# The tail of a transformer block in eight groups, the residual added by TensorE

**Profile.** The page is one execution under the profiler, slowest core; times in us unless marked ns, Lnnn a source line. Parts: engine busy times, 40 slices in busy tenths (PEclk is TensorE's granted clock), DMA queues, the critical chain, the costliest instruction groups (busy, mean ns, idle before and its releaser), DMA issues.

```text
span 550.2 us, 11400 instructions
## 1 busy us (share of the span) xinstructions
PE 438.9 (80%) x3772; PEld 330.6 (60%) x3772; DVE 350.0 (64%) x807; ACT 224.5 (41%) x487; POOL 299.3 (54%) x317
## 2 busy tenths in 40 slices
PE   0649999910739999999999999898898898888514
PEld 0527786800627777777777776666665676666313
DVE  3862247898974667777777777566566666666335
ACT  0753321669003444444444444444443444434201
POOL 7000002300037777777777777777777777777710
PEclk9959989755767999999999999999999999999955
DMA  8450010301525544554454454444444444458167
GB/s 185 98 124 1 2 53 1 154 25 81 243 71 184 185 168 157 177 169 164 166 170 168 167 171 168 166 132 160 167 130 164 147 150 166 161 135 248 53 239 226
DMA packets 47370, 78.35 MB, mean 142 GB/s; under 512 B 21040, under 2 KB 30256, under 8 KB 46960
## 3 DMA queue, kind: packets, MB, share of 16 engines
q1 hardware_dynamic: 38000, 63.33, 32.7%
q0 software_dynamic: 9344, 14.69, 11.5%
HBM read 22.81 MB, written 13.30 MB: 66 GB/s over the span
## 4 chain that ended last, share of the span: by engine, by line
PE 44%; POOL 25%; DVE 10%; issue 10%; DMA 5%; ACT 5%; SPq 0%; POOLq 0%; DVEq 0%; ACTq 0%
PE ps L1092 16%; POOL y_rows_of_picks L446 13%; POOL loop_mem L440 11%; PE ps L1105 9%; ACT arena L528 3%; PE ps L1071 3%; PE ps L983 3%; PE ps L1006 3%; DMA loop_mem<-token_rows,gather_idx 2%; PE ps L1095 2%; PE ps L970 2%; PE ps L971 1%; PE ps L1077 1%; DMA arena<-x_dram 1%; DVE g_mat L756 1%
## 5 line engine op out<-in xcount | busy, mean ns | idle before, releaser
L440 POOL DMA_INDIRECT loop_mem<-token_rows,gather_idx x142 | 139.6, 983 | 90.2 <-DVE gather_idx L795 47.2
L1092 PE MATMUL ps<-x_tile,w_ring 64*128 64x256 f32 x1420 | 174.7, 390 | 0.0
L446 POOL DMA_INDIRECT y_rows_of_picks<-loop_mem,scatter_idx x142 | 140.4, 989 | 43.3 <-issue 40.8
L827 DVE TENSOR_TENSOR a_mat<-loop_mem,ps 128x512 f32<-128x512 f32 x142 | 97.7, 688 | 97.8 <-ACT loop_mem L543 91.0
L1092 PEld LDWEIGHTS ps<-x_tile,w_ring 64*128 64x128 f32 x1420 | 132.8, 189 | 40.3 <-issue 27.2
L543 ACT ACTIVATE loop_mem<-ps 128x512 f32<-128x512 f32 x142 | 84.8, 597 | 98.3 <-PE ps L1092 98.3
L1105 PE MATMUL ps<-a_mat,w_ring 128*64 128x256 f32 x852 | 107.6, 388 | 0.0
L553 ACT COPY y_both<-ps 128x256 f32<-128x256 f32 x71 | 26.4, 372 | 119.3 <-PE ps L1105 119.3
L1105 PEld LDWEIGHTS ps<-a_mat,w_ring 128*64 128x64 f32 x852 | 54.8, 136 | 32.4 <-issue 11.0
L428 POOL TENSOR_TENSOR g_mat<-a_mat,stat 128x1024 f32<-128x1024 f32 x4 | 7.6, 1902 | 87.3 <-DVE stat L666 87.3
L1071 PE MATMUL ps<-ident,loop_mem 128*128 128x128 f32 x142 | 31.1, 302 | 26.5 <-DMA loop_mem<-token_rows,gather_idx 26.4
(11 more groups left out here) (168 smaller groups left out, 465.0 us busy)
## 6 DMA issues: line engine op xcount, KB each, us to landing
w_ring<-w_all SPq DMA_DIRECT2D x71, 384.0 KB
w_ring<-w_all SPq DMA_DIRECT2D x71, 192.0 KB
token_rows<-arena SPq DMA_DIRECT2D x1, 4352.0 KB, 11.8
loop_mem<-L_ffn_w_dram SPq DMA_DIRECT2D x16, 160.0 KB
loop_mem<-token_rows,gather_idx POOLq DMA_INDIRECT x142
y_rows_of_picks<-loop_mem,scatter_idx POOLq DMA_INDIRECT x142
arena<-x_dram SPq DMA_DIRECT2D x4, 512.0 KB, 8.3
x_rows<-a_mat SPq DMA_DIRECT2D x1, 2048.0 KB, 7.8
```

The source lines that it names most:

```text
L440: g.indirect_dma_start(x_rows[j][:, q, :], None, rows_dram, bass.IndirectOffsetOnAxis(ap=gather_idx[:, t, q:q + 1], axis=0)).then_inc(m_x[ ...
L446: g.indirect_dma_start(y_dram, bass.IndirectOffsetOnAxis(ap=scatter_idx[:, t, q:q + 1], axis=0), y_rows[j][:, q * C:(q + 1) * C], None).th ...
L827: v.tensor_tensor(h, silu_buf[p], ps[:, 2 * p + 1, :], ALU.mult).then_inc(m_hd, 1)
L1092: ins = t_.matmul(ps[:, bank, c % 2 * TILE:(c % 2 + 1) * TILE], w13_ring[j % RING][k, c * P:(c + 1) * P], x_tile[j % RING][k, :], start=Tr ...
```

**Timings so far.**

| what | us |
|---|---|
| median of 3 runs | 552.22 |
| the profiled execution, device time | 552.29 |
| its span, first to last instruction | 550.2 |
| TensorE (matmul) busy in the span | 438.9 |
| VectorE busy | 350.0 |
| GpSimd busy | 299.3 |
| ScalarE busy | 224.5 |
| last scatter landed, at | 526.4 |
| first load of picks issued, at | 526.6 |

**Task.**

```python
def reference(x, ...):                       # x: 2 x 64 x 64 x 64, float32
    x = x + _L0_conv_ref(_ln_c(x), Wa, ba, Wb, bb, Wg, bg, Wo, bo)
    t = _to_tokens(x)                        # 8192 tokens of 64 channels
    t = t + _L0_ffn_ref(_ln_t(t), router_w, w1, w2, w3)
    x = _from_tokens(t, x)
    return x

def _L0_ffn_ref(x, router_w, w1, w2, w3):    # E = 8 experts, H = 682 hidden
    probs = softmax(flat @ router_w.T)
    topk_probs, topk_idx = top_k(probs, 2)   # normalized to gates
    h = silu(einsum('nc,ehc->neh', flat, w1)) * einsum('nc,ehc->neh', flat, w3)
    y = einsum('neh,ech->nec', h, w2)
    return einsum('ne,nec->nc', gates, y)
```

**Modification.** The tail is cut into eight groups of eight rows. SyncE loads the first pick and ScalarE's queue the second. TensorE first writes the transposed residual into all eight PSUM banks with matmuls against the identity; VectorE adds only the two picks; TensorE accumulates the transposed sum onto the residual; ScalarE alone copies out. SyncE stores three times 16 rows and then twice eight rows (each in two transfers).

```diff
@@ -289,6 +288,14 @@
 
         def span(buf, g):
             return buf[:, 8 * g:8 * g + 8, :].rearrange("p h c -> p (h c)")
+
+        def all_scattered(eng):
+            for j in range(UNROLL):
+                eng.wait_ge(m_sc[j], (ROUNDS if j < LAST else ROUNDS - 1) * NQ * 16)
+
+        def load_picks(eng, k, n):
+            y_v = y_dram[k * N:(k + 1) * N, :].rearrange("(p h) c -> p h c", p=P)
+            eng.dma_start(span(y_in[k], n), y_v[:, 8 * n:8 * n + 8, :].rearrange("p h c -> p (h c)")).then_inc(s_yin[n], 16)
 
         def per_row(i):
             return stat[:, i, :]
@@ -379,20 +386,22 @@
             sp.dma_start(x1_back.rearrange("p h c -> p (h c)"), x1_dram.rearrange("(p h) c -> p (h c)", p=P)).then_inc(s_x1bk, 16)
 
 
-            for j in range(UNROLL):
-                sp.wait_ge(m_sc[j], (ROUNDS if j < LAST else ROUNDS - 1) * NQ * 16)
-            for q in range(4):
-                for k in range(K):
-                    y_v = y_dram[k * N:(k + 1) * N, :].rearrange("(p h) c -> p h c", p=P)
-                    sp.dma_start(group(y_in[k], q), group(y_v, q)).then_inc(s_yin[q], 16)
-            for q in range(4):
-                sp.wait_ge(s_oc_a, q + 1)
-                sp.wait_ge(s_oc_v, q + 1)
+            all_scattered(sp)
+            for n in range(8):
+                load_picks(sp, 0, n)
+
+            def store_rows(n0, n1):
+                sp.wait_ge(s_oc, n1)
                 for half in range(2):
-                    r0 = half * HH + q * 8
-                    sp.dma_start(out[:, :, r0:r0 + 8, :].rearrange("b c h w -> c b (h w)"),
-                                 y_out[half * C:(half + 1) * C, :, q * 8:q * 8 + 8, :].rearrange("c b h w -> c b (h w)")).then_inc(s_out, 16)
-            sp.wait_ge(s_out, 4 * 2 * 16)
+                    r0, r1 = half * HH + 4 * n0, half * HH + 4 * n1
+                    sp.dma_start(out[:, :, r0:r1, :].rearrange("b c h w -> c b (h w)"),
+                                 y_out[half * C:(half + 1) * C, :, 4 * n0:4 * n1, :].rearrange("c b h w -> c b (h w)")).then_inc(s_out, 16)
+
+            for q in range(3):
+                store_rows(2 * q, 2 * q + 2)
+            store_rows(6, 7)
+            store_rows(7, 8)
+            sp.wait_ge(s_out, 5 * 2 * 16)
 
         @block.gpsimd
         def _(pool):
@@ -568,10 +577,13 @@
             y_copy(ROUNDS - 1, LAST, False)
 
 
-            for q in range(4):
-                act.wait_ge(s_ot, 2 * q + 1)
-                a.copy(y_out[:, :, 8 * q:8 * q + 4, :].rearrange("p b h w -> p h b w"),
-                       ps[:, (2 * q) % 4, :].rearrange("p (h b w) -> p h b w", h=4, b=B)).then_inc(s_oc_a, 1)
+            all_scattered(act)
+            for n in range(8):
+                load_picks(act, 1, n)
+            for n in range(8):
+                act.wait_ge(s_ot, n + 1)
+                a.copy(y_out[:, :, 4 * n:4 * n + 4, :].rearrange("p b h w -> p h b w"),
+                       ps[:, n, :].rearrange("p (h b w) -> p h b w", h=4, b=B)).then_inc(s_oc, 1)
 
         @block.vector
         def _(dve):
@@ -885,20 +897,9 @@
                 gated_rows(ROUNDS - 1, j, False)
 
 
-            def add_picks(q):
-                dve.wait_ge(s_yin[q], 32)
-                if q == 0:
-                    dve.wait_ge(s_x1bk, 16)
-                link(v.tensor_tensor(group(y_in[0], q), group(y_in[0], q), group(y_in[1], q), ALU.add))
-                v.tensor_tensor(group(y_in[0], q), group(y_in[0], q), group(x1_back, q), ALU.add).then_inc(s_sum, 1)
-
-            add_picks(0)
-            for q in range(4):
-                if q + 1 < 4:
-                    add_picks(q + 1)
-                dve.wait_ge(s_ot, 2 * q + 2)
-                v.tensor_copy(y_out[:, :, 8 * q + 4:8 * q + 8, :].rearrange("p b h w -> p h b w"),
-                              ps[:, (2 * q + 1) % 4, :].rearrange("p (h b w) -> p h b w", h=4, b=B)).then_inc(s_oc_v, 1)
+            for n in range(8):
+                dve.wait_ge(s_yin[n], 32)
+                v.tensor_tensor(span(y_in[0], n), span(y_in[0], n), span(y_in[1], n), ALU.add).then_inc(s_sum, 1)
 
         @block.tensor
         def _(pe):
@@ -1142,18 +1143,22 @@
             y_back(ROUNDS - 1, LAST + 1)
 
 
+            def back_to_channels(src, n, first):
+                for i in range(4):
+                    ins = t_.matmul(ps[:, n, i * P:(i + 1) * P], src[:, 8 * n + 2 * i:8 * n + 2 * i + 2, :].rearrange("p h c -> p (h c)"),
+                                    ident[:, :], start=first and i == 0, stop=not first and i == 3)
+                return ins
+
+            pe.wait_ge(s_x1bk, 16)
             for n in range(8):
-                if n % 2 == 0:
-                    pe.wait_ge(s_sum, n // 2 + 1)
-                if n >= 4:
-                    if n % 2 == 0:
-                        pe.wait_ge(s_oc_a, n // 2 - 1)
-                    else:
-                        pe.wait_ge(s_oc_v, n // 2 - 1)
-                for i in range(4):
-                    src = y_in[0][:, 8 * n + 2 * i:8 * n + 2 * i + 2, :].rearrange("p h c -> p (h c)")
-                    ins = t_.transpose(ps[:, n % 4, i * P:(i + 1) * P], src, ident[:, :])
-                ins.then_inc(s_ot, 1)
+                if n == 6:
+                    pe.wait_ge(m_ys, NT)
+                elif n == 7:
+                    pe.wait_ge(m_ya, NT)
+                back_to_channels(x1_back, n, True)
+            for n in range(8):
+                pe.wait_ge(s_sum, n + 1)
+                back_to_channels(y_in[0], n, False).then_inc(s_ot, 1)
 
 
 # ---- launch: one core; inputs and output as the reference has them ----
```

More of the change, by code:

```diff
@@ L263, in metaformer_kernel @@
         m_tz = sem("tail_zeroed")
-        s_yin = [sem(f"picks_loaded{q}") for q in range(4)]
+        s_yin = [sem(f"picks_loaded{n}") for n in range(8)]
         s_sum = sem("picks_summed")
         s_ot = sem("out_transposed")
-        s_oc_a = sem("out_copied_by_act")
-        s_oc_v = sem("out_copied_by_dve")
+        s_oc = sem("out_copied")
         s_out = sem("out_stored")
```

**Estimate beforehand.** It took the DMA's loads and stores to bound the tail: 18.1 us from 528 to 546.1 us, plus about 0.6 and 0.7 us, given as a span of about 547.2 us, 3.0 us less. Predicted time: 549.2 us, range 547.0 to 551.0.

**Effect.** The kernel now needs 0.55% less time.

The median went from 552.15 us to 548.76 us (16 runs of each). The ratio of the fast runs, which leaves out two slow ones before and one after, is 0.9945, with a 95% interval of 0.9931 to 0.9959, or 3.0 us less (2.3 to 3.8 us). In the profiled executions the span went from 550.2 to 546.4 us. Of these 3.8 us, 1.0 us lies ahead of the tail: the first load of picks is issued at 526.59 us before and at 525.57 us after.

A forecast was written before the change was run, and what follows sets the result against it.

The forecast's parts named there:

- VectorE left the path: In the tail: VectorE's adds halve and its copies go, so the chain behind the transfers no longer sets the pace.
- the smaller last stores: At the tail's end: 1 KB rows of the last stores, with 2 KB pieces in the loads, cost about 0.6 us more.
- what is left afterwards: In the tail: only the DMA's own work remains, loads and stores in one unbroken run of 18.1 us from 528 us.
- The 0.7 us to close: At the end of the span: 0.7 us added after the DMA's loads and stores and the 0.6 us for small pieces.
- the end of the loads: In the tail: 4.19 MB at about 416 GB/s take 10.1 us, from about 528 us to near 538.2 us.
- TensorE: In the tail: about 1 us for a group of eight rows, which keeps up with the loads' 1.3 us.
- The way to the other side: Smaller load pieces run at 260 GB/s, loads take 16.1 us, kernel ends about 3 us later; slower by over 0.3%: 0.05.

**Why the prediction was right.**

**The main cause: VectorE left the path.** Before, VectorE had two adds of 1.22 us and a copy of 0.69 us for every 16 rows, 3.0 us with the gaps, while their loads took 2.6 us; its last copy ended 19.3 us after the first load's issue, though the last load had landed after 13.1 us. With the residual alone moved to TensorE, in the kernel before, the tail fell from 23.6 to 21.6 us. With VectorE's adds and copies put back into the changed kernel (TensorE then only transposes, its groups, queues and stores stay), the time was that of before (ratio 0.9994, interval 0.9975 to 1.0014, against 0.9945), and the tail grew from 20.8 to 22.6 us. The prediction said this, though it counted two copies per group for VectorE, which made one of them (ScalarE the other); and it said a gain of 3.0 us, of which 3.0 us were measured (2.3 to 3.8). The mechanism was right; that the size fits so well is in part luck, as the next parts show.

**A part that the prediction had the wrong way: the smaller last stores.** It added 0.6 us, read from no row, for their 1 KB rows and the smaller pieces of the loads. They do move slower: with the first three stores left out, the last four transfers moved 0.52 MB in 49.0% of 5.1 us, 210 GB/s against 260, by this estimate 0.5 us more. But nothing follows the last store, and what counts is its landing. In the four kernels whose last stores are of 128 KB and all issued by SyncE it is 2.8 us from the last issue to the end of the span; in the three whose last stores are of 256 KB it is 3.6 to 3.8 us. That is 0.7 us of the 2.8 us. Against it stands that SyncE issues the last store 1.2 us after the last copy and not 0.7 us. So, counted by where the 2.8 us lie: the last copy ends 2.6 us earlier, its last issue falls 0.5 us further behind it, and the landing takes 0.7 us less.

Of the 2.6 us at the last copy, 2.2 us came from the residual alone (19.3 to 17.2 us). Eight groups and two queues with VectorE's work put back brought 0.2 us there. With VectorE relieved, four groups instead of eight made the last copy 0.4 us later and the last issue another 0.8 us, as the copies then come too close together for SyncE's issues: 1.2 us in all. How much the second queue does was not tried alone. It can hardly be the start of the loads: two groups of eight rows, 1 MB, were in 5.4 us after the first issue (530.94 - 525.57), and the first group of 16 rows, the same bytes from one queue, after 5.3 us (531.85 - 526.59).

**The step that failed: what is left afterwards.** The prediction took loads and stores as one unbroken run of the DMA engines, 18.1 us, and the chain behind them as off the path. The sum was given as a span of 547.2 us; its terms (546.1, 0.6 and 0.7 us) add up to 547.4. 546.4 us were measured, so the sum came out near, but as a cause it is wrong. With three of the five stores left out, 1.57 MB or 6.0 us of such work less, the tail was 20.2 instead of 20.8 us. What sets the end is the load of the seventh of eight groups and what must follow it: 13.1 us to its landing, then 3.6 us for one add, TensorE on the last two groups and the last copy, and 4.1 us for the last issues and the landing, 20.8 us together. The last load lands at 14.2 us and is behind that chain by about 0.2 us. The last store landed 2.4 to 2.5 us after its issue, as it did with the first three stores left out and empty engines ahead of it, so the other stores work only through the loads: without the three, the seventh group lands 0.4 us and the last one 0.6 us earlier. The forecast hit since two misses cancel: counted from the first issue it had the loads end at 11.6 us and 9.0 us behind them, where 14.2 and 6.6 us were measured. The 0.7 us to close was read from no row either; from the landing of the last store to the end of the span about 0.4 us passed. A drain of the stores seems to stand close behind this chain: with one of the ten stores issued by ScalarE, the last issue came 0.5 us after the last copy and not 1.2 us, and the tail was 20.8 us all the same.

**A term that was mis-sized: the end of the loads.** It was put at 538.2 us, 10.1 us of loads from 528 us, which is 11.6 us after the first issue. In the kernel before, the last load in fact landed after 13.1 us, and in the changed one after 14.2 us. The rate of 416 GB/s was that of the best 2 us; the stretch from 529 to 531 us moved 339 GB/s in the changed kernel, and stores join from 534.6 us on.

**A second one: TensorE.** It was to need about 1 us for eight rows. That was read from transposes. The change uses a matmul against the identity instead, so that PSUM, TensorE's output memory, can accumulate, and for one 128x128 float32 block the trace has two matmul records where a transpose had one. At a clock of 0.50 eight rows took 2.1 us, from 530.22 us to the copy's start at 532.33 us, against 1.1 us for four transposes at the same clock in the kernel with VectorE's work put back. So TensorE was the next to fall behind the loads, which take 1.3 us for eight rows: it was busy without a break from 531 to 537 us. It caught up only when its clock rose. The windows of 1 us of the changed kernel (after the width: busy us of TensorE, its weight loads, VectorE, ScalarE and GpSimd, with records in brackets, then clock, DMA share and GB/s):

```profile
534.00:535.00 1.00, 1.00 (x4) 1.00 (x5) 0.39 (x1) 0.59 (x1) 0.00 (x0) 0.50 1.05 402
535.00:536.00 1.00, 1.00 (x8) 1.00 (x7) 0.35 (x2) 0.00 (x0) 0.00 (x0) 0.57 1.06 391
536.00:537.00 1.00, 1.00 (x11) 1.00 (x10) 0.65 (x1) 0.62 (x2) 0.00 (x0) 1.00 1.06 383
```

The granted clock goes from 0.50 (1.2 GHz) to 1.00 (2.4 GHz) near 535.9 us, after TensorE has worked since 530.2 us; the two last groups then take 2.2 us together. Before, it stayed at 0.50 through the tail, with TensorE idle for about 1 us between groups. The Trainium skill, in "TensorE: Matmul & The Clock Gate", section "Terms", calls the transpose mode 4x faster for FP32. Here a transpose was about 2 times as fast as the matmul against the identity, 1.1 against 2.1 us for eight rows at the same clock, and the measurement decides.

**The way to the other side did not happen.** Pieces of 2 KB in the loads were feared to run at 260 GB/s. With them the engines moved 383 to 405 GB/s in the windows from 531 to 539 us, and 386 to 404 GB/s from 533 to 539 us in the kernel without the first three stores, where nothing but loads was under way.

**What to carry to other kernels.**

Where loads, sums and copies run as a pipeline, compare each engine's time for one group with the time in which a group is loaded, and take work first from the engine that needs more; it pays until it falls under the load's time, and the last group's own add, transpose, copy and store remain whatever the rates. Before blaming full DMA engines for an end, leave a part of their bytes out: here three quarters of the stores were worth 0.6 us. The very last store has nothing behind it to hide in: halving it saved 0.7 us, as long as the engine that issues it is not behind with other issues. An operation that replaces another on an idle engine should be costed anew, at the clock which that engine has after idling.

**What the hardware showed unexpectedly.**

- Issuing the last store from an idle engine's queue right behind the copy brought nothing: the tail stayed at 20.8 us, and the last stores landed 2.9 to 3.2 us after their issue instead of 2.4 to 2.8 us.
- A store of 128 KB took 2.4 to 2.5 us from issue to landing even where the engines had been idle for 2 us before it (the kernel with three stores left out). The Trainium skill, in "DMA: Bandwidth & Descriptors", section "Anatomy of one DMA — SWDGE (gpsimd) path", states a fixed cost of about 2.0 us for one DMA issued by GpSimd; these were issued by SyncE, so no run here tests that figure, but 2.4 us for a small one is in keeping with it.
- An early load of the residual's products into PSUM (64 records, 7.3 us, at full clock) did not keep TensorE's clock up: the granted clock was 1.00 from 523 to 525 us, a mean of 0.66 from 525 to 527 us and 0.50 from 527 us on, TensorE having finished at 523.2 us.
